# A graph network kernel: TensorE's softmax steps moved from the head of a layer iteration to behind its logit, value and aggregation products

### Which function is being tuned?

```python
def _transformer_conv(x, src, dst, Wq, bq, Wk, bk, Wv, bv, Ws, bs):
    q = x @ Wq + bq
    k = x @ Wk + bk
    v = x @ Wv + bv
    skip = x @ Ws + bs
    logits = jnp.sum(q[dst] * k[src], axis=-1) * (1.0 / jnp.sqrt(jnp.asarray(d, x.dtype)))
    m = jax.ops.segment_max(logits, dst, num_segments=n)
    e = jnp.exp(logits - m[dst])
    z = jax.ops.segment_sum(e, dst, num_segments=n)
    alpha = e / jnp.maximum(z[dst], 1e-16)
    agg = jax.ops.segment_sum(alpha[:, None] * v[src], dst, num_segments=n)
    return agg + skip
...
x = _layernorm(x + _L0_gnn_ref(x, edge_attr_3, src, dst, L0_gnn_W1, L0_gnn_b1, L0_gnn_W2), axis=-1)
x = _layernorm(x + _L1_gnn_ref(x, edge_index, L1_gnn_Wq, ...), axis=-1)
```

### What does the change do?

In `layer_step` of TensorE the four softmax steps stand behind the logit products, the value product and the sums of the iteration, and ahead of its transposes, its skip product and its node work. No instruction is added or taken away, and the waits of each step go with it. The other engines' programs are as before.

```diff
                     if i == 0:
                         pe.wait_ge(s_fixbias, 16 * (l + 1))
-                    g = group_of(i, 3)
-                    if g is not None:
-                        c, n = chunks_of(g)
-                        pe.wait_ge(a_v, count(b0, GROUP_FIRST[g + 1] - 1))
-                        if l or g:
-                            pe.wait_ge(soft_dve, soft_count(l, g, 0, 6))
-                        nc.tensor.transpose(bank[7][0:n, 0:P], logit_c[:, c:c + n], ident[:, :]).then_inc(soft_pe, 1)
-                    g = group_of(i, 5)
...
-                    g = group_of(i, 8)
...
-                    g = group_of(i, 9)
...
                     if on(2):
                         t, k = i - 2, i % 2
...
                             mm = nc.tensor.matmul(agg_bank(t)[:, j * P:(j + 1) * P], hr[:, t % 3, j, :], sel[:, t % 2, j, :],
                                                   start=True, stop=True)
                         mm.then_inc(b_e[0], 1)
+                    g = group_of(i, 3)
+                    if g is not None:
+                        c, n = chunks_of(g)
+                        pe.wait_ge(a_v, count(b0, GROUP_FIRST[g + 1] - 1))
+                        if l or g:
+                            pe.wait_ge(soft_dve, soft_count(l, g, 0, 6))
+                        nc.tensor.transpose(bank[7][0:n, 0:P], logit_c[:, c:c + n], ident[:, :]).then_inc(soft_pe, 1)
+                    g = group_of(i, 5)
...
+                        pe.wait_ge(soft_dve, soft_count(l, g, 2, 6))
...
+                    g = group_of(i, 8)
...
+                        pe.wait_ge(soft_dve, soft_count(l, g, 4, 6))
...
+                    g = group_of(i, 9)
...
+                        pe.wait_ge(soft_dve, soft_count(l, g, 5, 6))
...
                     if fused and on(LAG + 2):
```

More of the change, by code:

```diff
@@ L1245, in layer_step @@
                         pe.wait_ge(s_fixbias, 16 * (l + 1))
-                    g = group_of(i, 3)
-                    if g is not None:
-                        c, n = chunks_of(g)
-                        pe.wait_ge(a_v, count(b0, GROUP_FIRST[g + 1] - 1))
-                        if l or g:
-                            pe.wait_ge(soft_dve, soft_count(l, g, 0, 6))
-                        nc.tensor.transpose(bank[7][0:n, 0:P], logit_c[:, c:c + n], ident[:, :]).then_inc(soft_pe, 1)
-                    g = group_of(i, 5)
[L1254 to L1260, removed]
-                    g = group_of(i, 8)
[L1262 to L1269, removed]
-                    g = group_of(i, 9)
-                    if g is not None:
-                        pe.wait_ge(soft_dve, soft_count(l, g, 5, 6))
-                        nc.tensor.transpose(bank[7][:, 0:P], lane_a[:, :], ident[:, :]).then_inc(soft_pe, 1)
                     if on(2):
@@ L1302, in layer_step @@
                         mm.then_inc(b_e[0], 1)
+                    g = group_of(i, 3)
[6 more added lines that the diff above has]
+                    g = group_of(i, 5)
+                    if g is not None:
+                        c, n = chunks_of(g)
+                        pe.wait_ge(soft_dve, soft_count(l, g, 2, 6))
+                        for k, (lane, e) in enumerate(((lane_m, 0), (lane_m, P - 1), (lane_z, 0), (lane_z, P - 1))):
+                            mm = nc.tensor.matmul(bank[7][0:1, P + k * GC:P + k * GC + n], lane[:, e:e + 1], ident[:, 0:n],
+                                                  start=True, stop=True)
+                        mm.then_inc(soft_pe, 1)
+                    g = group_of(i, 8)
+                    if g is not None:
+                        c, n = chunks_of(g)
+                        pe.wait_ge(soft_dve, soft_count(l, g, 4, 6))
+                        for k in range(2):
+                            nc.tensor.matmul(bank[7][0:n, 3 * P + k:3 * P + k + 1], row_fac[0:1, k, 0:n], one[0:1, 0:1],
+                                             start=True, stop=True)
+                        nc.tensor.matmul(bank[7][:, 3 * P + 2:3 * P + 3], one[0:1, :], row_w[0:1, 0:1],
+                                         start=True, stop=True).then_inc(soft_pe, 1)
+                    g = group_of(i, 9)
+                    if g is not None:
+                        pe.wait_ge(soft_dve, soft_count(l, g, 5, 6))
+                        nc.tensor.transpose(bank[7][:, 0:P], lane_a[:, :], ident[:, :]).then_inc(soft_pe, 1)
                     if fused and on(LAG + 2):
```

### What did one profiled run look like?

One profiled execution on the slowest core, in us unless ns is written; L12 is line 12 of the kernel. 1 busy time (PEld: TensorE's weight loads), 2 busy tenths in 40 slices (PEclk: granted clock), 3 DMA queues, 4 the chain that ended last, 5 costly groups with the idle time before them and its releaser, 6 DMA issues. The chain is left out here.

```text
span 2345.2 us, 52269 instructions
## 1 busy us (share of the span) xinstructions
PE 2089.2 (89%) x14280; PEld 1658.9 (71%) x14280; DVE 1992.9 (85%) x9892; ACT 1671.6 (71%) x3952; POOL 1327.5 (57%) x1381
## 2 busy tenths in 40 slices
PE   4899999999999999897998998889998988899882
PEld 4688888887778787676666576666676666677771
DVE  6787888889999999997888797777799988999993
ACT  2688888887788888873555773556766756788892
POOL 3566656640777777347774257772365653156576
PEclk6999999999999999997999997999999999999996
DMA  7887777775666665456887557886555545556562
GB/s 115 145 222 211 208 217 209 217 201 156 173 186 187 189 183 173 122 149 169 246 236 213 162 164 195 239 237 194 157 171 163 162 140 151 146 177 189 162 207 66
DMA packets 563583, 422.63 MB, mean 180 GB/s; under 512 B 82484, under 2 KB 490464, under 8 KB 563295
## 3 DMA queue, kind: packets, MB, share of 16 engines
q1 hardware_dynamic: 518959, 330.25, 49.1%
q0 software_dynamic: 43904, 88.44, 14.5%
q10 hardware_dynamic: 432, 0.60, 0.1%
HBM read 225.91 MB, written 194.74 MB: 179 GB/s over the span
## 5 line engine op out<-in xcount | busy, mean ns | idle before, releaser
L1005 POOL DMA_INDIRECT er<-u,slot_rows x588 | 565.3, 961 | 454.2 <-issue 315.5
L466 ACT ACTIVATE ob<-zb,fbias,ri 128x128 f32<-128x128 f32 x784 | 320.7, 482 | 2.8 <-DMA out_rows<-ob 2.8
L999 POOL DMA_INDIRECT found_rows<-table_d,chunk_i x196 | 190.7, 973 | 210.7 <-DVE chunk_i L1584 161.1
L1052 POOL DMA_INDIRECT out_rows<-hT,logit_c x196 | 193.0, 984 | 174.9 <-issue 173.1
L1005 POOL DMA_INDIRECT er<-in_x,dst_all x196 | 188.2, 960 | 100.4 <-issue 84.5
L743 DVE SCALAR_TENSOR_TENSOR g1T<-bseg,g1T,bank 128x128 f32<-128x128 uint8 x567 | 196.3, 346 | 45.4 <-PE bank L1300 20.9
L1005 POOL DMA_INDIRECT er<-in_x,src_all x196 | 187.7, 958 | 68.2 <-issue 57.9
L558 DVE TENSOR_SCALAR x<-yb,mv,ri 128x128 f32<-128x128 f32 x784 | 225.5, 358 | 0.0
L380 PEld LDWEIGHTS bank<-ws_s,h2T 128*128 128x128 f32 x1568 | 209.7, 194 | 8.5
L393 PE MATMUL bank<-w2a_s,xT 128*128 128x128 f32 x1568 | 211.2, 278 | 0.3 <-DVE ri L539 0.3
L380 PE MATMUL bank<-ws_s,h2T 128*128 128x128 f32 x1568 | 209.5, 277 | 0.0
(11 more groups left out here) (251 smaller groups left out, 5560.1 us busy)
## 6 DMA issues: line engine op xcount, KB each, us to landing
xr<-in_x SPq DMA_DIRECT2D x196, 256.0 KB
u<-e SPq DMA_DIRECT2D x196, 256.0 KB
out_rows<-ob SPq DMA_DIRECT2D x196, 256.0 KB
hs_d<-er SPq DMA_DIRECT2D x147, 256.0 KB
u<-r SPq DMA_DIRECT2D x98, 256.0 KB
hr<-hs_d SPq DMA_DIRECT2D x98, 256.0 KB, 3.6
bseg<-seg_d SPq DMA_DIRECT2D x147, 128.0 KB
msg_d<-mrow SPq DMA_DIRECT2D x49, 256.0 KB, 2.6
```

Of the source, the lines that this page charges most:

```text
L466: op = nc.scalar.activation(ob[:, k, j, :], zb[:, u % 4, j, :], ACT.Identity, scale=ri[:, u % 4, 0, j:j + 1], bias=fbias[:, u % 4, j:j + 1])
L999: gp.indirect_dma_start(found_rows[:, k, j, :], None, table_d, bass.IndirectOffsetOnAxis(chunk_i[:, c], 0)).then_inc(rank_in[k], 16)
L1005: gp.indirect_dma_start(er[:, t % 4, j, 0:D], None, rows, bass.IndirectOffsetOnAxis(ids[:, t * J + j:t * J + j + 1], 0)).then_inc(done[t % ...
L1052: gp.indirect_dma_start(out, bass.IndirectOffsetOnAxis(scat_all[:, t * J + j:t * J + j + 1], 0), hT[:, t * T + j * P:t * T + (j + 1) * P], ...
```

### What were the times without the change?

| | before |
|---|---|
| median of 3 runs | 2346.03 us (2339.69 to 2347.78) |
| profiled execution, own time | 2347.02 us |
| its span | 2345.2 us |
| PE busy | 2089.2 us (89%) |
| DVE busy | 1992.9 us (85%) |
| ACT busy | 1671.6 us (71%) |
| POOL busy | 1327.5 us (57%) |
| mean granted TensorE clock | 0.962 |

### Faster or slower?

The edit hardly moved the run time (+0.18%).

The kernel takes 2350.24 us (median of 36 runs, 2336.89 to 2356.64) against 2346.22 us before (36 runs beside them, 2339.62 to 2352.51): a ratio of 1.0018, interval 1.0010 to 1.0027.

What follows compares the result with a forecast made beforehand. The prediction took VectorE to set layer 2's pace, and the gathers, then a drain loop, that of layers 0 and 1. It summed 2346 - 12 + 10 = 2344 us, range 2332 to 2357.

Steps and rivals of the forecast that it cites:

- 12 of the 16.5 us go: Layer 2: of VectorE's 16.5 us waiting for logit products queued behind TensorE's softmax step, an estimated 12 us would vanish.
- a later softmax step costs nothing: Layers 0 and 1 during the gathers, 1.28 us each: VectorE waits for rows anyway, so no loss was expected.
- 4 to 6 us a layer, 10 us for two: Layers 0 and 1 behind the last gather: softmax steps enter the drain loop, an estimated loss of 10 us in all.
- estimated 1.36 us and some tenths: Drains of layers 0 and 1: time the softmax step behind the sums was to bring into the loop.
- some of the last but one: Drains: softmax steps of the last group but one, expected there beside three full steps of the last group; number not given.
- The same step also holds up the iterations before the gathers take over: Strongest way to slower: four or five more 1.4 us steps per layer, about 12 us, giving 2356 us; slower had 0.23.

### Why was the prediction right in its mechanisms and wrong in its sum?

The prediction put the kernel 2 us below the time before, and it came out 4 us above it. The main cause of the outcome is that the change does two things. In layer 2 it takes waits away, and in the drains of layers 0 and 1, the iterations behind the last gather, it puts VectorE's softmax behind TensorE's sums; the second costs a little more than the first gains. With the new order in layer 2 alone the kernel took 2341.0 us (ratio 0.9978, 0.9963 to 0.9993), with it in layers 0 and 1 alone 2358.8 us (1.0061, 1.0040 to 1.0081), with both 2350.2 us (1.0018, 1.0010 to 1.0027). The steps of the prediction that failed are the sizes of its two terms: the gain in layer 2, put at 12 us, measured about 8.5, and the cost in the drains, put at 10 us, measured 12.5.

*Layer 2: "12 of the 16.5 us go".* The mechanism was right. TensorE stood at the softmax step until VectorE had done the softmax work of the iteration before (3.37 us at one place), the logit products queued behind it, and VectorE then stood 3.42 us for them. The Trainium skill, in "TensorE: Matmul & The Clock Gate", section "Step-by-step: what each phase is for", says that matmuls stay in program order and only weight loads are pulled ahead. The trace agrees: in that iteration the logit products start at 1931.60, behind the blocked step; with the order changed they run in the middle of VectorE's softmax work and VectorE's wait there is gone. The size was too large. The waits, 16.5 us before, fell to 6.3 us in the changed kernel (10.2 less) and to 6.6 to 7.7 us in the three other kernels with this order in layer 2. The layer became 11.7 us shorter in the one profile and 7.0 to 8.2 in the three others; with the order in layer 2 alone the time fell by about 5 us. The estimate of 12 counted waits that only shrank: one of 3.4 us became 1.1, others of 2.3 and 1.95 became 1.6 and 0.7 to 0.9. The four profiles differ for the most part because TensorE's clock fell in some of them and not in others, at the same places. TensorE still stands about 1.9 us there for VectorE. At one of them (iteration 42) the granted clock was 0.53 to 0.61 over the next 7 us in all three profiles with the smaller gain, and 1.00 in the changed kernel's: from these logits to the next took 9.5 to 9.8 us there, against 7.2. So the 11.7 us of the changed kernel's own profile, close to the forecast 12, is the favourable case.

*The gathers: "a later softmax step costs nothing" while they set the pace.* Right. They came every 1.28 us before and every 1.29 us after, and the run with the old order in the drains alone, and the new one in all other iterations, brought layers 0 and 1 back to 333.1 and 335.3 us (333.9 each before). It holds in the other direction too. In the first iterations of a layer the change saves time: the logits of tile 13 come 5 us earlier after the layer's start, in layer 0 as in layer 1. The last gather comes no earlier (273.8 and 274.4 us after the start, 270.7 and 272.3 before; 271.2 to 274.1 in the four other kernels, whatever their order), so nothing of it is left at the end. Up to the value product from which the drain is counted a layer took 272.6 and 273.8 us, against 272.3 and 272.1 (269.3 to 273.3 in the other kernels). The Trainium skill's page "Perfetto Trace Analysis", section "Optimization Strategy", says that a kernel can have several regimes in which the most-contended engine changes. This case agrees in so far as its stages answer differently: the same move was worth about -8 us in layer 2, nothing beside the gathers and +6 us in each drain.

*The drains: "4 to 6 us a layer, 10 us for two".* This term was sized too small. The mechanism was right: with the step behind the sums, softmax and carry come one after the other in the loop from sums to sums. In one such iteration VectorE waits 1.57 us for the step, TensorE stands 1.39 us for the carry, and the iteration takes 5.15 us instead of 3.61; with the old order in the drains alone it is back at 3.60. The iterations that follow the full steps of the last group took 1.24, 1.54 and 1.81 us more in layer 0, about the estimated 1.36 us and some tenths; but the steps at its fringe, two of the last but one group and the short last one, added 1.09, 0.37 and 0.28 us, and the prediction's "some of the last but one" was not counted out. Together it is 6.3 us in layer 0 and 6.2 in layer 1, 12.5 us where the sum had 10. The whole drain, from that value product to the layer's end, took 67.5 to 68.1 us in the two kernels that have the steps behind the sums there, and 61.7 to 62.5 us in the four that do not. Layers 0 and 1 together became 13.9 us longer in the profile with the change and 10.8 with the change in these layers alone.

*"The same step also holds up the iterations before the gathers take over", the way to 2356 us.* It did not decide, though its mechanism is there. Those iterations did become longer (a value product waited 1.57 us for its carry at 1111 us): from a layer's first value product to its 14th took 67.7 and 68.3 us, against 60.8 and 59.9 before. But the first came 4.6 and 4.4 us earlier, and the gathers behind took up the rest: with the old order in the drains alone that stretch is still 64.8 and 67.2 us long, and the layers are back at 333.1 and 335.3.

So the sum that was -12 + 10 measured about -8.5 (the mean of the four profiles with the new order in layer 2, against the one before) + 12.5, which is the +4 us of the 36 runs. Either correction alone would have turned the forecast gain into a loss, of 1.5 us by layer 2's and 0.5 us by the drains'. That the sum meets the measured time so closely is in part luck: by the times of the two kernels with one half of the change each, the terms are about -5 us (-8.7 to -1.6 by its interval) and +13 us (+9.4 to +19.0), and their sum of 8 us agrees with the 4 only because these intervals are wide. A sum of two terms of nearly equal size and opposite sign carries the errors of both; by the profiles each was within 4 us, and the sign still came out wrong.

### What carries over to other kernels?

A step that waits for another engine holds up all that stands behind it on its own engine, and what waits for its result is held up by all that stands ahead of it, so look at both sides before it is moved. Where stages have different limits, price the move in each and choose the place by stage, or find the place that is good in all: behind the logit products and ahead of the value product, the steps gave 2338.3 us, ratio 0.9968 (0.9955 to 0.9981). In a drain, where the chain from engine to engine is the limit, count every iteration that has the step, not only the full ones.

### What did the runs show of the hardware that was not expected?

TensorE's clock made layer 2 come out differently with the same order. At the same place, iteration 42, TensorE stood 1.86 us for VectorE in the changed kernel and 1.88 us in the one with layer 2 alone. In the timelines L1256 and L1287 are the logit products, and L380 is a product of the node work. First the changed kernel:

```profile
1932.70 0.40 PE L1253 MATMUL bank<-fixes,ends 96*128 96x129 bf16 x4 [1.86 <-DVE logit_c L1845]
1932.94 1.11 PE L1256 MATMUL bank<-a_s,hT 128*128 128x129 f32 x8
...
1935.43 1.05 PE L380 MATMUL bank<-ws_s,h2T 128*128 128x128 f32 x8
```

and of the kernel with layer 2 alone:

```profile
1920.05 0.40 PE L1284 MATMUL bank<-fixes,ends 96*128 96x129 bf16 x4 [1.88 <-DVE logit_c L1850]
1920.28 1.62 PE L1287 MATMUL bank<-a_s,hT 128*128 128x129 f32 x8
...
1923.95 1.92 PE L380 MATMUL bank<-ws_s,h2T 128*128 128x128 f32 x8
```

The busy times by stretch, whose columns end with granted clock, DMA share and GB/s, give the changed kernel's clock there:

```profile
1934.00:1942.00 8.00, 7.83 (x61) 6.57 (x61) 7.61 (x46) 4.87 (x12) 4.98 (x6) 1.00 0.52 160
```

and that of the other:

```profile
1922.00:1932.00 10.00, 10.00 (x57) 8.68 (x56) 7.25 (x42) 4.64 (x10) 7.40 (x8) 0.72 0.44 130
```

In the second the clock was at the lower of its two levels, 1.2 GHz, for part of the stretch, and eight matmuls took 1.92 us instead of 1.05. VectorE then waited 1.62 us for them, and the next logits came 9.5 us after these, against 7.2. In the other two kernels with this order in layer 2 the clock fell here as well (0.53 and 0.59 over the 7 us behind these logits' start). Before the change, behind a stand of 3.37 us, the clock had fallen as well, to 0.81 in the stretch from 1934 to 1942. The length of the stand does not decide it: earlier in the layer, at iteration 18, TensorE stood 1.86 us in the kernel with layer 2 alone and the granted clock was 0.84 over the 7 us of the logits behind it, while after 1.93 us in the kernel with the old order in the drains it stayed at 1.00. What does decide it is not settled here.
